# Layer 1's recurrence cut into time-major chunks, with its decay scans in an earlier stage and filler matmuls in two attention stages

### What does this kernel compute?

```python
def step(carry, xs):
    r, state = carry
    qt, kt, vt = xs
    r = decay * r + kt * vt
    retained = (qt * r).reshape(B, D)
    inp = retained @ Wi.T + bi
    gate = jax.nn.sigmoid(inp @ Wg.T + bg)
    blended = gate * state + (1.0 - gate) * inp
    state = jnp.tanh(blended @ A.T + inp @ Bm.T)
    out = state @ Wo.T + bo
    return ((r, state), out)
_, outs = lax.scan(step, (r0, s0), (qh, kh, vh))
...
x = x + _L1_xattn_ref(_layernorm(x, axis=-1), ctx_1024, ctx_1024, ...)
```

### Which lines change?

1. The recurrence's squares (ScalarE) and 16 decay scans (VectorE) move into the start of layer 0's experts: two scans ahead of the split of the router's weights, 14 behind it. Their result stays on chip in a tile of its own.
2. In the recurrence's stage `retained` is written time-major, and all later tiles are time-major, so a chunk is 32 time steps of all 16 sequences. Only the first chunk goes through the input product, gates and kept part before the loop. The other three go through it inside the loop, a piece (one ScalarE or VectorE instruction of 512 columns, or three matmuls) on a step, at the step numbers set by the table RET_HI to U_MM. On a step with a TensorE piece the three fillers are left out.
3. In the attention of layers 2 and 3 the first steps get filler matmuls of 512 columns: 6, 5, 4 and 3 behind the first half of the scores, 6, 5 and 4 behind the second half.

```diff
@@ -754,7 +754,8 @@
...
-        s = sems(nc, p, "affine x_beta scaled summed")
+        s = sems(nc, p, "affine x_beta scaled summed a1_bias squared decayed")
+        squares = m.h[1]
...
         @block.sync
         def _(sp):
             router_sync(sp, r, w["f0_wr"], w["f0_br"])
+            sp.dma_start(g.a1_bias[:, :], w["a1_bias"]).then_inc(s["a1_bias"], 16)
             load_expert_weights(sp, m.sem, m.raw, w["f0_w"], E)
...
@@ -786,12 +788,28 @@
...
+            for c in range(NCH):
+                tok = slice(c * CH, (c + 1) * CH)
+                act.activation(squares[:, tok], g.ctxt[:, tok], ACT.Square).then_inc(s["squared"], 1)
             router_scalar(act, r, "pair_bias")
+            act.wait_ge(s["decayed"], B)
             dense_scalar(act, g, m, ACT.Relu, E)
...
         @block.vector
         def _(dve):
+            def decay(b):
+
+                dve.wait_ge(s["squared"], b // TPC + 1)
+                seq = slice(b * S, (b + 1) * S)
+                dve.tensor_tensor_scan(g.r[:, seq], g.a1_bias[:, 3:4].to_broadcast([128, S]), squares[:, seq],
+                                       0.0, ALU.mult, ALU.add).then_inc(s["decayed"], 1)
+
+            dve.wait_ge(s["a1_bias"], 16)
+            for b in range(2):
+                decay(b)
             router_split_vector(dve, r, True)
+            for b in range(2, B):
+                decay(b)
             split_weights_hi(dve, m.sem, m.w_hi, m.raw, 0, 0, m.bias)
             dense_vector(dve, g, r, m, E, "pair_bias", GATE0)
...
@@ -1187,65 +1205,62 @@
...
+        bias, half = g.a1_bias, sb(nc, ctx, p + "half", 1)
...
-        u = kv
+        u = sb(nc, ctx, p + "u", T)
...
-        acc = inp
-        out_by_time = acc[:, :].rearrange("p (b t) -> p t b", t=S)
+        s = sems(nc, p, "w raw w_hi w_lo half zero ret ret_hi ret_lo inp_mm inp inp_hi inp_lo gate_mm "
+                             "tanh gate keep u u_hi u_lo gs step st_hi st_lo state out_mm out")
+        acc = n.rows
+        acc_by_time = acc[:, :].rearrange("p (b t) -> p t b", t=S)
...
+        IN_BANK, GATE_BANK, OUT_BANK, U_BANK = 0, 1, 2, 4
+        RET_HI, RET_LO, IN_MM, IN, IN_HI, IN_LO, GATE_MM = 0, 1, 3, 5, 6, 7, 9
+        TANH, KEEP, GATE, U, U_HI, U_LO, U_MM = 11, 12, 13, 14, 15, 17, 19
+        ST_HI, ST_LO, OUT_MM, OUT = 22, 23, 25, 27
...
+        def by_sequence(x, c):
+
+            return x[:, :].rearrange("p (t b) -> p b t", b=B)[:, c * TPC:(c + 1) * TPC, :]
+
+        def early(t, task):
+
+            k, rest = divmod(t, TB)
+            return k + 1 if rest == task and k + 1 < NCH else None
+
+        def late(t, task):
+
+            k, rest = divmod(t, TB)
+            return k - 1 if rest == task and k >= 1 else None
...
         @block.vector
         def _(dve):
-            dve.memset(states[:, :, 0], 0.0).then_inc(s["zero"], 1)
+            dve.memset(column(state, 0), 0.0).then_inc(s["zero"], 1)
...
+            dve.wait_ge(s["raw"], 16)
+            dve.tensor_copy(w_hi[:, :], raw[:, :]).then_inc(s["w_hi"], 1)
             ln_shift_vector(dve, n, g.x, NCH - 2)
             ln_shift_vector(dve, n, g.x, NCH - 1)
-            dve.wait_ge(s["raw"], 16)
-            dve.tensor_copy(w_hi[:, :], raw[:, :]).then_inc(s["w_hi"], 1)
-            dve.wait_ge(s["bias"], 16)
...
             def retain(c):
-
-                dve.wait_ge(s["kv"], c + 1)
-                for b in range(c * TPC, (c + 1) * TPC):
-                    dve.tensor_tensor_scan(r[:, b * S:(b + 1) * S], bias[:, 3:4].to_broadcast([128, S]), kv[:, b * S:(b + 1) * S],
-                                           0.0, ALU.mult, ALU.add).then_inc(s["r"], 1)
-                dve.wait_ge(s["r"], (c + 1) * TPC)
                 dve.wait_ge(n.sem["turned"], c + 1)
-                dve.tensor_tensor(chunk(ret, c), bank(g, c), chunk(r, c), ALU.mult).then_inc(s["ret"], 1)
...
+                dve.tensor_tensor(by_sequence(ret, c), bank(g, c).rearrange("p (b t) -> p b t", t=S),
+                                  chunk(g.r, c).rearrange("p (b t) -> p b t", t=S), ALU.mult).then_inc(s["ret"], 1)
...
-            retain(0)
-            for c in range(1, NCH):
-                retain(c)
-                retained_lo(c - 1)
-            retained_lo(NCH - 1)
-            for c in range(NCH):
-                input_lo(c)
-            gates_of(0)
-            for c in range(1, NCH):
-                gates_of(c)
-                u_lo(c - 1)
-            u_lo(NCH - 1)
-            dve.wait_ge(s["gate"], NCH)
-            dve.wait_ge(s["zero"], 1)
...
+            for c in range(NCH):
+                retain(c)
+            retained_lo(0)
+            input_lo(0)
+            keep_of(0)
+            u_of(0)
+            gate_of(0)
+            u_lo(0)
+            dve.wait_ge(s["zero"], 1)
             for t in range(S):
+                if t % TB == 0:
+                    dve.wait_ge(s["gate"], t // TB + 1)
                 dve.wait_ge(s["state"], t)
-                dve.tensor_tensor(gs[t % 2][:, :], gates[:, :, t], states[:, :, t], ALU.mult).then_inc(s["gs"], 1)
-                if tail_at(t, 1) is not None:
-                    states_lo(tail_at(t, 1))
+                dve.tensor_tensor(gs[t % 2][:, :], column(gate, t), column(state, t), ALU.mult).then_inc(s["gs"], 1)
+                if early(t, RET_LO):
+                    retained_lo(early(t, RET_LO))
+                if early(t, IN_LO):
+                    input_lo(early(t, IN_LO))
+                if early(t, KEEP):
+                    keep_of(early(t, KEEP))
+                if early(t, GATE):
+                    gate_of(early(t, GATE))
+                if early(t, U):
+                    u_of(early(t, U))
+                if early(t, U_LO):
+                    u_lo(early(t, U_LO))
+                if late(t, ST_LO) is not None:
+                    states_lo(late(t, ST_LO))
             states_lo(NCH - 1)
...
-            def u_hi(c):
-                act.wait_ge(s["u"], c + 1)
-                act.activation(chunk(part_hi, c), chunk(u, c), ACT.Copy).then_inc(s["u_hi"], 1)
-
-            act.wait_ge(s["bias"], 16)
-            inputs(0)
-            inputs(1)
-            tanh_of(0)
-            inputs(2)
-            tanh_of(1)
-            inputs(3)
-            tanh_of(2)
-            u_hi(0)
-            tanh_of(3)
-            for c in range(1, NCH):
-                u_hi(c)
+                act.wait_ge(s["gate_mm"], k + 1)
+                act.activation(chunk(tanh, k), bank(g, GATE_BANK), ACT.Tanh, bias=half[:, 0:1], scale=0.5).then_inc(s["tanh"], 1)
+
+            def u_hi(k):
+                act.wait_ge(s["u"], k + 1)
+                act.activation(chunk(part_hi, k), chunk(u, k), ACT.Copy).then_inc(s["u_hi"], 1)
...
             def states_hi(k):
                 act.wait_ge(s["state"], (k + 1) * TB)
-                act.activation(time_major(chunk(part_hi, k)), states[:, :, 1 + k * TB:1 + (k + 1) * TB].rearrange("p b t -> p t b"),
-                               ACT.Copy).then_inc(s["st_hi"], 1)
+                act.activation(chunk(part_hi, k), state[:, B + k * CH:B + (k + 1) * CH], ACT.Copy).then_inc(s["st_hi"], 1)
 
             def outputs(k):
                 act.wait_ge(s["out_mm"], k + 1)
-                act.activation(out_by_time[:, k * TB:(k + 1) * TB, :], time_major(bank(g, k)), ACT.Identity,
+                act.activation(acc_by_time[:, k * TB:(k + 1) * TB, :], bank(g, OUT_BANK).rearrange("p (t b) -> p t b", b=B), ACT.Identity,
...
+            retained_hi(0)
+            inputs(0)
+            inputs_hi(0)
+            tanh_of(0)
+            u_hi(0)
             for t in range(S):
                 act.wait_ge(s["step"], t + 1)
-                act.activation(states[:, :, t + 1], g.psum[:, NCH * BANK + t * B:NCH * BANK + (t + 1) * B], ACT.Tanh).then_inc(s["state"], 1)
-                if tail_at(t, 0) is not None:
-                    states_hi(tail_at(t, 0))
-                if tail_at(t, 3) is not None:
-                    outputs(tail_at(t, 3))
+                act.activation(column(state, t + 1), g.psum[:, U_BANK * BANK + t * B:U_BANK * BANK + (t + 1) * B], ACT.Tanh).then_inc(s["state"], 1)
+                if early(t, RET_HI):
+                    retained_hi(early(t, RET_HI))
+                if early(t, IN):
...
+                    u_hi(early(t, U_HI))
+                if late(t, ST_HI) is not None:
+                    states_hi(late(t, ST_HI))
+                if late(t, OUT) is not None:
+                    outputs(late(t, OUT))
             states_hi(NCH - 1)
             outputs(NCH - 1)
...
-
-            def inputs(c):
-
-                pe.wait_ge(s["ret_lo"], c + 1)
-                product3(pe, bank(g, NCH + c), weight(w_hi, W_IN), weight(w_lo, W_IN), chunk(part_hi, c), chunk(part_lo, c)).then_inc(s["inp_mm"], 1)
-
-            def gates_of(c):
-
-                pe.wait_ge(s["inp_lo"], c + 1)
```

(192 more changed lines are left out.)

13 lines of the change are left out of this document (removed).

### Where does the old version spend its time?

The page is one execution under the profiler, slowest core; times in us unless marked ns, Lnnn a source line. Parts: engine busy times, 40 slices in busy tenths (PEclk is TensorE's granted clock), DMA queues, the critical chain, the costliest instruction groups (busy, mean ns, idle before and its releaser), DMA issues. The chain is left out here.

```text
span 1348.8 us, 22034 instructions
## 1 busy us (share of the span) xinstructions
PE 1163.3 (86%) x7643; PEld 829.2 (61%) x7681; DVE 903.6 (67%) x1732; ACT 705.2 (52%) x1283; POOL 418.9 (31%) x447
## 2 busy tenths in 40 slices
PE   4999999489999918999679977994899999889977
PEld 3888787377777714444465543663677677546655
DVE  3687777378888894222468964655688888835646
ACT  3666665257777623222346633552555555345545
POOL 3433233143333320000125533642222232136531
PEclk8999999779999957999779987995899999979969
DMA  5000000010010000000000010001000000000001
GB/s 150 2 1 2 1 1 1 7 47 31 16 31 0 1 10 0 0 1 1 12 13 17 6 20 1 3 1 51 17 17 17 17 17 1 12 0 2 2 17 31
DMA packets 16600, 19.57 MB, mean 15 GB/s; under 512 B 6785, under 2 KB 12801, under 8 KB 16513
## 3 DMA queue, kind: packets, MB, share of 16 engines
q1 hardware_dynamic: 15648, 16.19, 4.1%
q10 hardware_dynamic: 864, 2.23, 0.5%
HBM read 17.36 MB, written 1.05 MB: 14 GB/s over the span
## 5 line engine op out<-in xcount | busy, mean ns | idle before, releaser
L1035 DVE TENSOR_TENSOR f_h_lo<-f_h,f_h_hi 128x512 fp32r<-128x512 f32 x128 | 124.5, 972 | 21.6 <-ACT f_h_hi L968 18.4
L674 DVE TENSOR_TENSOR f_h_lo<-f_h,f_h_hi 128x512 fp32r<-128x512 f32 x144 | 118.9, 866 | 24.8 <-ACT f_h_hi L653 24.4
L1854 DVE TENSOR_REDUCE a_top<-psum 128x8 f32<-128x1024 f32 x64 | 78.4, 1225 | 84.4 <-PE psum L1617 84.4
L960 ACT ACTIVATE f_silu<-psum 128x512 f32<-128x512 f32 x128 | 76.2, 595 | 84.2 <-PE psum L69 84.0
L644 ACT ACTIVATE f_h<-psum,f_bias 128x512 f32<-128x512 f32 x144 | 97.6, 687 | 37.8 <-PE psum L69 37.4
L67 PE MATMUL psum<-f_h_hi,f_w_hi 128*128 128x512 f32 (+1 forms) x272 | 109.5, 402 | 5.7 <-DVE f_h_lo L1035 5.2
L1747 ACT ACTIVATE a_probs_t<-psum 128x1024 f32<-128x1024 f32 x64 | 65.6, 1024 | 78.4 <-PE psum L1633 78.4
L68 PE MATMUL psum<-f_h_lo,f_w_hi 128*128 128x512 f32 (+1 forms) x272 | 106.5, 391 | 0.0
L2018 POOL TENSOR_TENSOR a_probs<-a_probs,a_rden 128x1024 f32<-128x1024 f32 x32 | 60.9, 1902 | 146.7 <-DVE a_rden L2304 146.7
L69 PE MATMUL psum<-f_h_hi,f_w_lo 128*128 128x512 f32 (+1 forms) x272 | 106.1, 390 | 0.0
L1028 DVE TENSOR_TENSOR f_h<-f_silu,psum 128x512 f32<-128x512 f32 x128 | 87.3, 683 | 25.3 <-ACT f_silu L960 23.3
(11 more groups left out here) (312 smaller groups left out, 3058.5 us busy)
## 6 DMA issues: line engine op xcount, KB each, us to landing
f_raw<-in_f_w SPq DMA_DIRECT2D x9, 514.5 KB, 3.6
f_raw<-in_f_w SPq DMA_DIRECT2D x8, 544.0 KB, 3.4
a_qk<-in_a_w ACTq DMA_DIRECT2D x4, 512.0 KB, 7.5
f_raw<-in_f_w SPq DMA_DIRECT2D x8, 192.0 KB, 2.4
x_rows<-in_x SPq DMA_DIRECT2D x4, 256.0 KB, 9.5
ctxt<-in_ctx_t SPq DMA_DIRECT2D x4, 256.0 KB, 9.5
out_x<-x_rows SPq DMA_DIRECT2D x1, 1024.0 KB, 5.1
a_probs_t<-in_pick_expert SPq DMA_DIRECT2D x1, 512.0 KB, 3.5
```

What stands on the lines that cost most here:

```text
L674: dve.tensor_tensor(m.h_lo[q][:, h], m.h[q][:, h], m.h_hi[q][:, h].bitcast(F32), ALU.subtract).then_inc(s[f"h_lo{q}"], 1)
L1035: dve.tensor_tensor(m.h_lo[q][0:size, h], m.h[q][0:size, h], m.h_hi[q][0:size, h].bitcast(F32), ALU.subtract).then_inc(s[f"h_lo{q}"], 1)
```

### How fast was the old version?

| what | value |
|---|---|
| time, median of 3 runs | 1351.39 us (1349.98 to 1359.01) |
| the profiled execution: its time, its span | 1350.58 us, 1348.8 us |
| mean granted TensorE clock of the span | 0.91 of full speed |
| busy share of the span | PE 86%, DVE 67%, ACT 52%, POOL 31% |
| granted clock from 810 to 815, 815 to 820 and 820 to 830 us (start of layer 2's attention) | 1.00, 0.65, 0.50 |
| granted clock from 1190 to 1195, 1195 to 1200 and 1200 to 1215 us (start of layer 3's attention) | 1.00, 0.54, 0.50 |
| recurrence's stage: last tanh of the loop starts | 653.26 us |
| layer 0's experts: VectorE idle before its first instruction, waiting for the router's bias from memory | 6.98 us |
| there: split of the first weights on VectorE starts; first product of the experts; first gates ready on TensorE | 275.23, 278.39, 285.79 us |

### What happened to the run time?

The edit saved 1.4% of the run time.

| | before | after |
|---|---|---|
| median of the timed runs | 1351.66 us (4 runs) | 1334.78 us (1333.52 to 1335.85, 4 runs) |
| ratio, with its 95% interval | | 0.9864 (0.9827 to 0.9902) |
| span of the profiled execution | 1348.8 us | 1333.5 us |
| mean granted TensorE clock | 0.91 | 0.925 |

The account below looks back on a forecast made before the run. The prediction took a chain across engines, not any engine's load, to set the recurrence stage's time. Its terms, -18 + 3 - 1 + 2 - 8 = -22 us, gave 1330 us, between 1320 and 1341.

Parts of the forecast that it names:

- The loop starts 18 us earlier: Recurrence's stage, ahead of the loop: with one chunk passing, first tanh near 515 us instead of 533.34, 18 us gone, scans included.
- the chain of one chunk: Recurrence's stage, behind the retained products: seven ScalarE or VectorE links and three products, some 12 us in all.
- The loop grows by 3 us: Recurrence's loop: most pieces fit the 0.72 us idle, three matmuls overrun by some 0.2 us; net 3 us charged.
- the strided reading of finished chunks: Recurrence's loop: strided readings of the state, 1.1 us, become contiguous, set against the pieces' overrun.
- The end of the stage: End of the recurrence's stage, behind the loop: gives back 1 us.
- The scans fit where VectorE waits for memory: Layer 0's experts: 6.8 us of scans go into VectorE's wait; 14 ahead of the first weight split cost about 2 us.
- Fillers hold the clock in layers 2 and 3: Attention of layers 2 and 3: full clock for some five halves, worth about 4 us a layer, 8 in all.
- fillers that fit into the wait: Score halves, layers 2 and 3: fillers fit VectorE's wait for scores, which grows from 1.31 to 2.26 us at half clock.
- Nothing else moves: Rest of the kernel: the forecast's sum has no term for stretches outside the recurrence, the scans' new place and the fillers.
- the sum of -22 us: Whole kernel: loop start -18, loop +3, stage's end -1, scans +2, fillers -8 us.

### Why was the prediction right, and which of its terms were not?

The forecast of 1330 us, between 1320 and 1341, was met by 1334.8. The main cause is the recurrence's stage: it fell from 173.7 to 149.1 us, by 24.6. Time-major tiles took 12.3 of that off (a kernel with only these had a stage of 161.4 us); passing three chunks inside the loop instead of ahead of it took 7 to 8 (with all four ahead the stage is 157.5); moving the scans out took 5.6 (30.8 against 25.2 us to the first tanh with the scans put back). The parts are known to within 2 us, by which the same code of this stage differs between traces. In the traced executions 9.3 us were given back elsewhere.

1. *The loop starts 18 us earlier, since one chunk instead of four passes ahead of it and the scans are gone.* Right: from the stage's first instruction to its first tanh 43.1 us became 25.2, and the chain of one chunk, forecast at 12 us, took 12.2. The chunks are the larger part: with all four ahead it is 34.9 us, with the scans put back 30.8, and with both 40.1, so some 9.5 us go with the chunks, 5.4 with the scans and 3.0 with the time-major tiles. It holds although a new wait of 1.3 us came in: the weight split now stands before the last norm shifts, and one of them took 1.50 us instead of 0.15, beside GpSimd's subtraction of 1.53 us.

2. *The loop grows by 3 us, for its pieces overrun their steps.* Wrong in sign: it fell from 119.9 to 115.8 us. The pieces cost 2.3 us (113.5 us without them). What the sum missed is the step itself. A plain step fell from 0.906 to 0.88 us, since its VectorE product and its tanh work on 16 neighbouring columns (176 and 184 ns; 189 and 199 with a stride). Over 127 steps that is 3.3 us. The prediction counted the strided reading of finished chunks, which stretched three groups of steps by some 1.6 us each, but set it against the pieces as a smaller term; with the time-major tiles such a group is stretched by 0.4 to 0.5 us, by contiguous reading and by pieces spread over later steps, which no run separates. With only the time-major tiles the loop took 113.2 us. The end of the stage gave back 2.6 us, where 1 was forecast. The Trainium skill, "SBUF — State Buffer", section "Door 1: The DMA port swizzle", says that each access which crosses to a new 16-byte line pays a penalty; the traces agree, with 1117 ns against 623 for 512 columns on ScalarE.

3. *The scans fit where VectorE waits for memory, and cost 2 us there.* Under-sized: the recurrence starts 7.6 us later, so the move bought nothing (1335.54 us with the scans put back, 1334.78 without). VectorE was indeed idle for 7.4 us, but the scans could not use it: they waited for the bias, which came from memory at the end of that idle time. Then the first scan began 0.13 us after GpSimd's addition of beta and took 4.64 us instead of 0.4. That wait alone is not the loss, for before the change a copy of 5 columns waited for the same addition, 3.25 us instead of 0.14. The loss is that nearly all the scans now come behind the addition, 14 of them in 4.52 us, ahead of the first weight split: from the addition's start to that split 4.45 us became 9.76, so 5.3 us where 2 were forecast. Of the other 2.3 us, 0.7 were there before the addition began (271.45 us instead of 270.78), and 1.6 came up behind the split, where the granted clock was 0.83 instead of 1.00 in the 10 us from the first gates on. With the addition left out the scans nearly fit: the split started at 276.09 us, where it started at 274.81 with the scans put back; the recurrence started 3.8 us earlier than in the changed kernel, and the time fell to 1331.07 us. The Trainium skill, "SBUF — State Buffer", section "Who interferes with whom", says that a VectorE instruction with two SBUF inputs contends with a GpSimd instruction that reads SBUF; the traces agree, for this scan and for the norm shift in point 1; the copy, with one input, is not a case of that sentence.

4. *Fillers hold the clock in layers 2 and 3 and give 8 us.* The mechanism was right and the term was mis-sized: against the kernel before they gave 0.4 and 1.5 us, against the changed kernel without them 1.3 and 1.6. The clock did stay at 1.00 where it had been 0.50, and the fourth maximum came 1.9 us sooner in layer 2 and 2.9 us sooner in layer 3. But behind the fourth half TensorE has no idle time, and 16 of the 33 fillers took their own time from the next scores: VectorE waited 2.17 us and more for the fifth to seventh half again. The step that failed is "fillers that fit into the wait": VectorE's wait was taken for idle time of TensorE, which by then also had the shifted scores and the weighing to do. With the first 17 fillers alone the halves took 79.5 us in either layer, 5.5 and 6.6 us less than before the change, the clock stayed at 1.00, and the kernel took 1325.57 us.

5. *Nothing else moves*, which the sum implies. Wrong by about 5 us. Layer 1's experts and the start of layer 2's attention are the same code and took 154.2 us instead of 149.3, 1.4 us of it in the experts and 3.5 in the attention. In the attention the granted clock was lower, 0.73 instead of 0.82 from its first instruction to its first maximum: 32 small products of layer 2's energy gates took 6.53 us at a clock of 0.56 instead of 3.83 at 1.00. Five of the seven kernels after the change took 154.1 to 154.3 us for this stretch, two took 148.9 and 149.0; of those two one had fewer fillers in a later stretch, one another prologue of the recurrence. So it goes with no one part of the change. The Trainium skill, "TensorE: Matmul & The Clock Gate", section "What's actually happening", says that one kernel can run a different number of its first matmuls at the lower clock from run to run; that would fit, but with one trace for each kernel no run here shows it.

Together: 24.6 us off in the recurrence, 1.8 in the halves and 1.6 between layers 2 and 3; 7.6 on ahead of the recurrence, 4.9 behind it and 0.2 at the program's end. That is 15.3, by which the spans differ. That the sum of -22 us came near is in part luck: terms that were too good (scans by 5.6 us, fillers by 6, untouched code by 5) met one that was too bad by 7 (the loop) and one by 1.6 (the stage's end), and untouched code between layers 2 and 3 gave 1.6 more.

### What carries over to other kernels?

In a loop of short steps look first at the stride of what each step touches: here the time-major tiles took 12.3 us off the stage, more than passing three chunks inside the loop (7 to 8). A filler matmul is free only where TensorE itself is idle, not where another engine waits for TensorE: read TensorE's timeline between two waits, and stop the fillers where it has no gap. Work moved into another engine's idle time costs nothing only if its own inputs are there at the start of that time, and if nothing that runs beside it locks it out: look also for the small instruction that already waits there, as the copy of 5 columns did.

When a variant's total says "no effect", compare the stages before believing it: a lower clock in untouched code, in the one kernel and not in the other, hid 5 of the 7 to 8 us that the chunks were worth.

### What did the runs show of the hardware that was not expected?

- Matmuls of 512 columns whose moving data has a stride of 512 bytes start 0.54 us apart at the full clock; with neighbouring columns 0.23 us. Before, then after the change, TensorE's timeline:

```profile
522.10 0.72 PE L1413 MATMUL psum<-a_inp_hi,a_w_lo 128*128 128x512 f32 x1
522.64 0.72 PE L1411 MATMUL psum<-a_inp_hi,a_w_hi 128*128 128x512 f32 x1
```

```profile
533.02 0.39 PE L1438 MATMUL psum<-a_inp_lo,a_w_hi 128*128 128x512 f32 x1
533.25 0.39 PE L1438 MATMUL psum<-a_inp_hi,a_w_lo 128*128 128x512 f32 x1
```

- A VectorE instruction on 4 columns took 1.50 us instead of 0.15 when a GpSimd instruction on 640 columns had started 0.06 us earlier, and ended with it (VectorE, after the change; GpSimd's ran from 505.47 to 507.00 us). The same pair stands in the traces of all six variants, with 1.49 or 1.50 us; before the change the two do not meet, and it took 0.16:

```profile
505.53 1.50 DVE L112 SCALAR_TENSOR_TENSOR a_ln_shift<-a_ln_mv,a_ln_rstd 128x4 f32<-128x4 f32 x1 [0.57 <-POOL a_ln_rstd L133]
```

- 17 fillers in three bursts kept the clock at 1.00, also through the stretch behind them, in which TensorE was busy 3.56 of 5 us with no filler left. Without fillers it fell in the first halves, to 0.63 (800 to 805 us) and then 0.50 (805 to 820 us).
